# Two post-norm layers with attention and experts: expert bias as a matmul, attention output transposed in 32x32 blocks

### Which function is being tuned?

```python
# attention of 32 heads (head size 16), causal
attn = jax.nn.softmax(scores, axis=-1)
out = jnp.einsum('bhqk,bhkd->bhqd', attn, v)
out = out.transpose(0, 2, 1, 3).reshape(bs, seq_len, d_model)
return out @ w_o.T + b_o
...
# experts: the pair (i = 0, 1) is picked by the first token of each batch
pre = jnp.einsum('bsd,edf->ebsf', h, w1) + b1[:, None, None, :]
act = jnp.stack([jnp.tanh(pre[0]), gelu(pre[1]), silu(pre[2])])
expert_out = jnp.einsum('ebsf,efd->ebsd', act, w2) + b2[:, None, None, :]
...
moe_out = moe_out + top_val[..., i:i + 1] * expert_out[j, batch_idx]
```

### Which lines change?

The bias of the selected experts is loaded by index, one row each to partitions 0 and 32 of a cleared tile; ScalarE rounds both rows, VectorE replaces row 32 by the rest, and a matmul with ones over 33 rows starts each accumulation in PSUM. GpSimd's sums and VectorE's row selection go. In the attention loop, VectorE transposes the value bank in blocks of 32x32, divides, and transposes back; ScalarE and VectorE take high and low parts of each 128 columns within the loop, as they do for the projection's weights. TensorE's transposes of `OT` and `Otok` go, and the projection runs chunk by chunk (`h` outside, `t` inside).

```diff
+BR = 32
+WO1_AT = (4, 5)
-RATIO_AT, FIRST_EXP_AT, RANK_AT, TOP_AT, BIAS_AT = 4, 4, 7, (9, 17), (10, 18)
+RATIO_AT, FIRST_EXP_AT, RANK_AT, TOP_AT, BIAS_AT = 4, 4, 7, (9, 17), 16
+BIAS_LOAD_AT = 13
...
 # SyncE
+            def load_bias(b, expert):
+                sp.wait_ge(s_b2z, 1)
+                if b:
+                    sp.wait_ge(s_b2l, b)
+                for i, ab in enumerate("AB"):
+                    for row in (0, BR):
+                        sp.dma_start(b2r[row:row + 1, i, :], dram["b2"][bass.ds(expert[ab], 1)]).then_inc(s_b2d, 16)
...
             sp.dma_start(gwr[:], dram["gwr"]).then_inc(s_gwd, 16)
-            sp.wait_ge(s_ot, NKV * B)
-            sp.wait_ge(s_tp, 4 * (TPP["O1", B - 1] + 1))
-            sp.dma_start(b2b[:], dram["b2"].partition_broadcast(P)).then_inc(s_b2d, 16)
+            load_bias(0, picked)
...
 # GpSimd
-            def residual(b):
-                pool.wait_ge(s_w, b + 1)
-                pool.wait_ge(s_b2, b + 1)
-                if b:
-                    pool.wait_ge(s_tp, 4 * (TPP["M", 1] + 1))
-                if b == 0:
-                    pool.wait_ge(s_acc, T)
-                for half in range(2):
-                    ts = slice(2 * half, 2 * half + 2)
-                    for i, k in enumerate((SLOTS.index((b, "A")), SLOTS.index((b, "B")))):
-                        nc.gpsimd.tensor_tensor(tmp[:], b2s[b][:, i, None, :].to_broadcast([P, 2, H]),
-                                                wslot[k][:, ts, None].to_broadcast([P, 2, H]),
-                                                ALU.mult).then_inc(s_zt, 1)
-                        zt[0] += 1
-                        pool.wait_ge(s_zt, zt[0])
-                        nc.gpsimd.tensor_tensor(xs[b][:, ts, :], xs[b][:, ts, :], tmp[:], ALU.add).then_inc(s_zb, 1)
-                        pool.wait_ge(s_zb, zt[0])
-            for b in range(B):
-                residual(b)
+            pool.wait_ge(s_eq, 16 * B)
+            nc.gpsimd.memset(b2r[:], 0.0).then_inc(s_b2z, 1)
...
 # ScalarE
+                def out_hi(G):
+                    act.wait_ge(s_on, 4 * b + G + 1)
+                    evac(OTh1[:, G, :], OT[:], s_ohi)
...
-                for k in range(2):
-                    split_hi(n, flat(wo1h[:, 2 * k:2 * k + 2, :]))
-                    n += 1
+                    if gg in WO1_AT:
+                        k = WO1_AT.index(gg)
+                        split_hi(n, flat(wo1h[:, 2 * k:2 * k + 2, :]))
+                        n += 1
+                    if gg in (2, 4, 6):
+                        out_hi(gg // 2 - 1)
                 tp_hi(("A1", 1) if b == 0 else ("M", 0))
-                act.wait_ge(s_o, NKV * (b + 1))
+                out_hi(NKV // 2 - 1)
...
+            def bias_hi(b):
+                act.wait_ge(s_b2d, 64 * (b + 1))
+                evac(b2p[b][:], b2r[:], s_b2h)
...
 # VectorE
-                def out_from_psum(gg):
+                def out_normed(gg):
                     gi = b * NKV + gg
+                    o, m = ob32[gg % 2], nrm[gg // 2 % 2]
                     dve.wait_ge(s_o, gi + 1)
-                    nc.vector.tensor_copy(OT[:], ps[:, 6, :]).then_inc(s_oe, 1)
-                def out_tokens(gg):
...
+                    nc.vector.transpose(o[:].rearrange("p k c -> p (k c)"), ps[:, 6, :]).then_inc(s_oe, 1)
+                    dve.wait_ge(s_oe, gi + 1)
+                    step(nc.vector.reciprocal(orec[:], o[:, :, HD]))
+                    half = HD * (gg % 2)
+                    step(nc.vector.tensor_tensor(m[:, :, half:half + HD], o[:, :, 0:HD],
+                                                 orec[:, :, None].to_broadcast([P, S // 32, HD]), ALU.mult))
+                    if gg % 2:
+                        nc.vector.transpose(OT[:], m[:].rearrange("p k c -> p (k c)")).then_inc(s_on, 1)
+                def out_lo(G):
+                    dve.wait_ge(s_on, 4 * b + G + 1)
+                    dve.wait_ge(s_ohi, 4 * b + G + 1)
+                    sub(OTl1[:, G, :], OT[:], OTh1[:, G, :], s_olo)
...
                 for t in range(T):
-                    if k:
-                        dve.wait_ge(s_zb, T * b + 2 * (t // 2 + 1))
                     nc.vector.scalar_tensor_tensor(xs[b][:, t, :], ps[:, t, :], wslot[k][:, t:t + 1], xs[b][:, t, :],
                                                    ALU.mult, ALU.add).then_inc(s_acc, 1)
-            def bias_rows(b):
...
+            def bias_lo(b):
+                dve.wait_ge(s_b2h, b + 1)
+                sub(b2p[b][BR:BR + 1], b2r[BR:BR + 1], b2p[b][BR:BR + 1], s_b2l)
...
 # TensorE
-                def by_token(gg):
...
-                by_token(NKV - 2)
                 for kt in range(T):
                     values(NKV - 1, kt)
-                by_token(NKV - 1)
-                pe.wait_ge(s_ot, NKV * (b + 1))
-                transposes(("O1", b), Otok)
                 n += 2
                 pe.wait_ge(s_wlo, n)
                 for h in range(HT):
-                    xt_ready(("A1", 1) if b == 0 else ("M", 0), h)
-                for h in range(HT):
-                    xt_ready(("O1", b), h)
-                for t in range(T):
-                    for h in range(HT):
+                    pe.wait_ge(s_olo, HT * b + h + 1)
+                    for t in range(T):
+                        if h == 0:
+                            xt_ready(("A1", 1) if b == 0 else ("M", 0), t)
                         last = mm3(ps[:, t, :], OTh1[:, h, tok(t)], OTl1[:, h, tok(t)], wo1h[:, h, :], wo1l[:, h, :],
                                    h == 0, h == HT - 1)
...
+            def bias_rows(k, t):
+                b, ab = SLOTS[k]
+                pe.wait_ge(s_b2l, b + 1)
+                mm(ps[:, t, :], onesf[0:BR + 1, :].bitcast(F32R), b2p[b][:, "AB".index(ab), :], start=True, stop=False)
```

More of the change, by code:

```diff
@@ L232, in post_ln_layers @@
         assert end <= pf_end <= a0_end
-        (Qop, Kop, Vs, Otok, mtok, mTh0, mTh1, mTl0, mTl1, OT, orec, OTh1, OTl1), a_end = region(pf_end, [
+        (Qop, Kop, Vs, ob0, ob1, nrm0, nrm1, mtok, mTh0, mTh1, mTl0, mTl1, OT, orec, OTh1, OTl1), a_end = region(pf_end, [
             ("Qop", [P, PAIRS, S], F32R), ("Kop", [P, NKV, S], F32R), ("Vs", [P, T, NKV, VW], F32),
-            ("Otok", [P, T, H], F32), ("mtok", [P, 2, 2, HP, T], F32),
+            ("ob0", [P, S // 32, 32], F32), ("ob1", [P, S // 32, 32], F32), ("nrm0", [P, S // 32, 32], F32),
+            ("nrm1", [P, S // 32, 32], F32), ("mtok", [P, 2, 2, HP, T], F32),
             ("mTh0", [2 * HP * T, P], F32R), ("mTh1", [2 * HP * T, P], F32R), ("mTl0", [2 * HP * T, P], F32R),
@@ L239, in post_ln_layers @@
         mTh, mTl = [mTh0, mTh1], [mTl0, mTl1]
+        ob32, nrm = [ob0, ob1], [nrm0, nrm1]
         Qs = [Qs0, at("Qs1", [P, NH, HR], F32R, pf_end + size([P, PAIRS, S], F32R) + size([P, NKV, S], F32R)
@@ L265, in post_ln_layers @@
         (mvl, sdl, rsl), m_end = region(m_end, [("mvl", [P, T, 2], F32), ("sdl", [P, T], F32), ("rsl", [P, T], F32)])
-        (b2s0,), m_end = region(m_end, [("b2s0", [P, 2, H], F32)])
-        b2s = [b2s0, at("b2s1", [P, 2, H], F32, p_end)]
+        (b2r,), m_end = region(m_end, [("b2r", [BR + 1, 2, H], F32)])
         assert m_end <= pf_end
@@ L273, in post_ln_layers @@
         eal, m_end = region(m_end, [(f"eal{i}", [P, S], F32R) for i in range(FE)])
-        (b2b, tmp), m_end = region(m_end, [("b2b", [P, E, H], F32), ("tmp", [P, 2, H], F32)])
+        b2p, m_end = region(m_end, [(f"b2p{i}", [BR + 1, 2, H], F32R) for i in range(B)])
         assert m_end <= a_end - 2 * HT * S * 4
@@ L324, in post_ln_layers @@
         s_s2, s_p, s_pm = sem("a1_scores"), sem("a1_probs"), sem("a1_probs_masked")
-        s_o, s_oe, s_ob, s_ot = sem("a1_outT"), sem("a1_outT_read"), sem("a1_out_by_token"), sem("a1_out_tokens")
+        s_o, s_oe, s_on = sem("a1_outT"), sem("a1_outT_read"), sem("a1_out_normed")
+        s_ohi, s_olo = sem("a1_out_hi"), sem("a1_out_lo")
         s_cos, s_xb, s_xb0 = sem("a1_x_cos"), sem("a1_residual_bias"), sem("a0_residual_bias")
@@ L336, in post_ln_layers @@
         s_t2, s_eh, s_el = sem("m_act_both"), sem("m_act_hi"), sem("m_act_lo")
-        s_zt, s_zb, s_b2 = sem("m_bias_term"), sem("m_bias_added"), sem("m_bias_selected")
+        s_b2z, s_b2h, s_b2l = sem("m_bias_cleared"), sem("m_bias_hi"), sem("m_bias_lo")
         s_acc, s_last = sem("m_acc"), sem("m_last_output")
@@ L354, in table @@
             return t[:, k, None, :].to_broadcast([P, NH + NKV, HD]).rearrange("p h (i c) -> p h i c", c=2)
[L356 to L362, removed]
+        TP = {("A0", 0): 0, ("A0", 1): 1, ("F0", 0): 2, ("F0", 1): 3, ("A1", 0): 4, ("A1", 1): 5, ("M", 0): 6,
+              ("M", 1): 7}
         TPP = {key: k - 2 for key, k in TP.items()}
@@ L367, in post_ln_layers @@
         Y = {("A0", 0): 0, ("A0", 1): 1, ("A1", 0): 2, ("A1", 1): 3}
-        TPB = {("F0", 0): 4, ("F0", 1): 4, ("A1", 0): 4, ("O1", 0): 4, ("A1", 1): 0, ("O1", 1): 4, ("M", 0): 0, ("M", 1): 0}
```

(93 more changed lines are left out.)

### What did one profiled run look like?

How to read it: one execution, slowest core, us unless ns; L and a number is a source line. 1 busy time by engine, 2 the same in 40 slices (tenths; PEclk the granted TensorE clock), 3 DMA queues, 4 the chain that set the end, 5 groups by cost and what they waited for, 6 DMA issues and landing times. The chain is left out here.

```text
span 770.5 us, 8723 instructions
## 1 busy us (share of the span) xinstructions
PE 649.3 (84%) x3332; PEld 481.3 (62%) x3332; DVE 477.1 (62%) x744; ACT 330.7 (43%) x484; POOL 131.3 (17%) x158
## 2 busy tenths in 40 slices
PE   5879999999999999757779878857779879899096
PEld 4658888888888887643445457733344558677074
DVE  3777543436553345789931164889953178799986
ACT  3575453323442332530057741510077834965541
POOL 2100000000000004230024401410044300018720
PEclk9999999999999999989999999989999999999589
DMA  7603232231323210000020010000000041132021
GB/s 277 212 4 113 90 120 85 82 104 59 124 83 113 91 54 1 0 1 0 4 86 1 1 55 0 1 1 0 4 5 29 1 143 35 31 121 68 27 96 55
DMA packets 14581, 45.83 MB, mean 59 GB/s; under 512 B 2896, under 2 KB 3408, under 8 KB 14032
## 3 DMA queue, kind: packets, MB, share of 16 engines
q1 hardware_dynamic: 14544, 45.34, 17.4%
HBM read 42.97 MB, written 2.10 MB: 58 GB/s over the span
## 5 line engine op out<-in xcount | busy, mean ns | idle before, releaser
L1291 PE MATMUL ps<-XTh,fwh 128*128 128x512 f32 x224 | 88.3, 394 | 0.0
L1292 PE MATMUL ps<-XTh,fwl 128*128 128x512 f32 x224 | 88.3, 394 | 0.0
L1293 PE MATMUL ps<-XTl,fwh 128*128 128x512 f32 x224 | 88.3, 394 | 0.0
L710 ACT ACTIVATE Pt<-ps 128x1024 f32<-128x1024 f32 (+1 forms) x96 | 76.2, 894 | 22.7 <-PE ps L1507 22.7
L810 DVE TENSOR_TENSOR fwl<-raw,fwh 128x1536 fp32r<-128x1536 f32 x28 | 49.2, 1756 | 43.9 <-ACT fwh L558 43.5
L527 POOL TENSOR_SCALAR_AFFINE_SELECT Pt<-Pt 128x256 f32<-128x256 f32 (+1 forms) x96 | 46.8, 495 | 169.5 <-ACT Pt L710 169.5
L1086 DVE TENSOR_REDUCE mtok<-ps 128x2 f32<-128x1024 f32 x64 | 66.6, 1083 | 2.7 <-PE ps L1466 1.9
L1145 DVE COPY OT<-ps 128x512 f32<-128x512 f32 x16 | 11.1, 692 | 74.6 <-PE ps L1531 74.6
L1033 DVE TENSOR_TENSOR hh<-sg,ps 128x512 f32<-128x512 f32 x28 | 19.2, 687 | 60.2 <-PE ps L1293 60.1
L1463 PE MATMUL ps<-Kop,Qop 128*128 128x384 f32 (+1 forms) x128 | 43.0, 418 | 13.7 <-DVE mtok L1091 5.3
L558 ACT ACTIVATE hhi<-hh 128x512 fp32r<-128x512 f32 x28 | 17.7, 633 | 82.2 <-DVE hh L1033 82.2
(11 more groups left out here) (279 smaller groups left out, 1473.9 us busy)
## 6 DMA issues: line engine op xcount, KB each, us to landing
raw<-in_w_ffn SPq DMA_DIRECT2D x28, 768.0 KB, 4.3
raw<-in_w_moe SPq DMA_DIRECT2D x32, 256.0 KB, 2.6
raw<-in_w_qkv SPq DMA_DIRECT2D x5, 768.0 KB, 4.4
xT<-in_xT SPq DMA_DIRECT2D x2, 1024.0 KB, 9.0
xs<-in_x SPq DMA_DIRECT2D x2, 1024.0 KB, 10.2
raw<-in_w_o SPq DMA_DIRECT2D x4, 512.0 KB, 3.5
out<-xs SPq DMA_DIRECT2D x8, 256.0 KB, 2.4
b2b<-in_b SPq DMA_DIRECT2D x1, 768.0 KB, 4.5
```

Source lines behind the costliest of these rows:

```text
L710: nc.scalar.activation(out, src, ACT.Exp, scale=SCALE1).then_inc(s_p, 1)
L1291: mm(out, lh, rh, start=first, stop=False)
L1292: mm(out, ll, rh, start=False, stop=False)
L1293: return mm(out, lh, rl, start=False, stop=last)
```

### How fast was the old version?

| what | before |
|---|---|
| time, median of 3 runs | 774.51 us (773.17 to 778.12) |
| profiled execution, its time and its span | 772.21 us, 770.5 us |
| busy: TensorE, VectorE, ScalarE, GpSimd | 84%, 62%, 43%, 17% |
| granted clock of TensorE, mean | 0.959 |
| granted clock 700 to 722 us, 722 to 745 us | 0.81, 0.66 |
| TensorE in the attention loop of the first batch | busy 45.50 of 51.00 us (390 to 441 us) |
| ScalarE in the same stretch | busy 38.15 us |
| four transposes of `OT` in a group of that loop, start to the next start | 0.53 us |

### What happened to the run time?

Faster: a run takes 4.2% less time than it did.

| what | before | after |
|---|---|---|
| time, median (lowest to highest) | 775.7 us (773.17 to 778.12, 4 runs) | 745.2 us (737.92 to 751.48, 4 runs) |
| the same kernels once more | 773.67 us (771.99 to 777.5, 11 runs) | 740.34 us (737.66 to 749.88, 6 runs) |
| profiled execution, its time and its span | 772.21 us, 770.5 us | 737.92 us, 736.2 us |
| busy: TensorE, VectorE, ScalarE, GpSimd | 84%, 62%, 43%, 17% | 88%, 62%, 45%, 13% |
| granted clock of TensorE, mean | 0.959 | 0.975 |

The ratio after to before is 0.9576 (95% interval 0.9477 to 0.9674), and in the second comparison 0.9565 (0.9539 to 0.9592): about 33 us. The times after are spread over 13 us, more than those before, and the mean granted clock orders them (737.66 us at 0.977, 741.45 us at 0.971, 749.88 us at 0.955); slow executions are left out of the ratios.

What follows compares the result with a forecast made beforehand. Three things were taken to hold TensorE: the expert-stage wait, GpSimd's sums stretching VectorE, and late output projections. Gains of 19.5 + 2 + 18 + 4 less 3.7, about 40 us, gave 734 us (724 to 747 us).

Steps and rivals of the forecast that it cites:

- The wait in the expert stage: TensorE's 21.56 us standstill for VectorE's accumulation of the second expert would shrink to 2 us, giving 19.5 us.
- The clock behind that wait: After the expert-stage wait, twelve matmuls took 4.8 us instead of 2.8 us at the lower clock; 2 us gained.
- The projections: After each attention loop, the projection would start on three finished head chunks, gaining 9 us per batch, 18 us.
- The attention loop: TensorE loses four transposes of 0.53 us a group, but ScalarE gets conversions: 4 us of a possible 7 us.
- The bias matmuls: In the expert stage, sixteen bias matmuls at 0.23 us each would cost 3.7 us.
- The way to a slower kernel: 128x512 VectorE transposes of 4.8 us would hold eight chunks 7 us each: 54 us back, about 788 us; slower 0.02.

### Why was the prediction right?

The forecast was 734 us (724 to 747); the kernel took 745.2 us, and 740.34 us when measured once more, against 775.7 and 773.67 us before. The time lies within the range, 6 to 11 us above its middle. The main causes are two. GpSimd no longer reads SBUF beside VectorE in the expert stage, which gave 14.5 of the 19.25 us by which a wait of TensorE fell (21.56 us to 2.31 us): with GpSimd's sums put back on spare tiles, with nobody waiting for them, the wait was 16.79 us and the kernel took 763.66 us. The other 4.8 us of that wait were not taken apart. And the output projection of each attention starts right behind the values instead of 9.3 us later; with the attention part alone the kernel took 759.28 us against 773.23 us.

- The wait in the expert stage: 19.5 us were forecast, 19.25 us came (21.56 - 2.31). Right in size and half right in its reason. The forecast said that the accumulation waits for GpSimd's bias sums and that these sums also stretch VectorE. Only the second is so: the sums that the accumulation needs had ended at 710.5 us, and VectorE came to it at 732.01 us, having worked since 716 us without a pause at 2 to 3 us for what takes 0.69 us alone. Memsets of the same GpSimd time left VectorE's subtractions at 0.69 us and the wait at 2.32 us: the reads do it.
- The clock behind that wait: 2 us forecast. In the change's profile the 20 us behind the wait ran at a granted clock of 1.00 (2.4 GHz), where before they began with eleven matmuls some 0.43 us apart. That holds there, but partly by luck: in the kernel with the memsets the clock stood at 0.50 (1.2 GHz) from 708 to 718 us, behind a wait just as short (2.32 us), and in the kernel with bias matmuls over 128 rows at 0.66 from 700 to 705 us, behind 2.31 us.
- The projections: 18 us forecast, 2 x 9.3 us came. Both start with the end of the value matmuls, on three finished chunks, and in the first batch the fourth chunk was ready 4.7 us before TensorE came to it.
- The attention loop: 4 us forecast, 3.2 us came by the starts of the last value matmuls: 2.9 us in the first batch (52.86 to 50.00 us from the last maxima) and 0.3 us in the second (55.19 to 54.85 us), where the clock stood at 0.70 from 563 to 568 us and the second group's value matmuls took 3.37 us instead of 2.36 us.
- The bias matmuls: 3.7 us forecast, as 16 times the 0.23 us of any matmul in the stream. This is the term that was mis-sized: in the stream a 33-row matmul costs 0.62 us, 16 x 0.62 = 9.9 us. Over 128 rows, 126 of them zero, it costs 0.24 us; that kernel took 738.87 us, a gain that its interval does not separate from none.
- The sum with the measured terms: 19.25 + 2 + 18.6 + 3.2 - 9.9 = 33 us, all read from one profile of each kernel; 33.3 us is the difference of the second comparison's medians, 34.3 us that of the profiled spans.
- The way to a slower kernel, a transpose of 4.8 us, is far: a 128x512 transpose on VectorE took 0.72 us, and the copy that it replaces 0.69 us. ScalarE waited 3.8 us once in each batch for a normed chunk, behind the loop, where TensorE had three chunks to work on.

The Trainium skill, "SBUF — State Buffer", section "Who interferes with whom", says that a VectorE instruction with two SBUF inputs contends with a GpSimd instruction that reads SBUF, and not with one that only writes it. The traces agree on both halves: 2.06 to 2.83 us beside GpSimd's sums, 0.69 us beside its memsets, for a subtraction that takes 0.69 us alone. The Trainium skill, "TensorE: Matmul & The Clock Gate", section "Why this matters for your kernels", says that a single matmul over 32 rows takes the same time as one over 128. No run here shows a single one; within a stream of 128-row matmuls the two are not the same, 0.62 us for 33 rows and 0.24 us for 128.

What stays open: in some executions of kernels with the new attention the clock falls to 0.50 in the second batch's maxima stage (52.1 us instead of 47.1 us), which no profile of the full change showed; the executions of the change that took 741 to 751 us have a lower mean clock, but where they lose it was not seen. The expert stage is a second candidate, since two kernels whose wait was as short lost their clock there.

### What carries over to other kernels?

When a profile shows VectorE busy all through a wait, compare the duration of its operations with the same ones elsewhere before looking for a semaphore: with two SBUF inputs a 128x512 one took up to four times as long beside a GpSimd that reads SBUF, and a 128x12 one 1.96 us instead of 0.17 us, as it ended only when GpSimd's instruction did. Moving those sums to a few matmuls was worth 17 us even though nothing had waited for the sums themselves. Chunks of an accumulated product can be ordered so that the last one's preparation hides behind the first three. A matmul with few rows is not cheap in a stream of full ones: padding it with zero rows to 128 took it from 0.62 to 0.24 us.

### What did the hardware show that was not expected?

- A 33-row matmul among 128-row ones cost 0.62 us; its weight load and that of the matmul behind it were not made ahead of their matmuls, and the loads stood idle for 0.36 and 0.24 us before them.
- Eight GpSimd memsets, 19.36 us, left VectorE's operations with two SBUF inputs at 0.69 us; GpSimd sums of about the same length made them 3 to 4 times as long, while a reduction of 128x12, with one input, stayed at 0.17 us beside the sums. Beside the last memset, one operation that reads a single 128x512 operand took 1.78 us instead of 0.53 us.
- With the attention part alone, TensorE's clock was 0.50 from 508 to 524 us in a stage in which it was 1.00 in the changed kernel, with the same instructions.
